# Scores of the first attention in groups of 32 dims: two products of 308 columns a step

## What was changed

The spread keys are now made for groups of 32 dims, that is 4 heads: in each group of 32 partitions, `kblk` holds the group's own 4 heads, 4 x 77 = 308 columns, a quarter of the width. A step's 8 heads are two products, each over 32 rows (partitions) and 308 columns, into one bank each. VectorE reads the maximum and the subtraction from two banks, 308 columns in each. VectorE makes the keys of the first batch in one operation ahead of the first queries, not in two around them. The buffer that is later used for other rows is given its own name, `held`, and the gate's logits move by 128 columns in their bank.

```diff
+RG = 32
+HG = RG // DH
+WG = HG * M
...
-CONST_PARTS = [("ident", P), ("headmask", H), ("blockmask", J * HH), ("before", P),
+CONST_PARTS = [("ident", P), ("headmask", HG), ("blockmask", J * HH), ("before", P),
...
-        kblk = sb("kblk", [P, B, H, M])
+        held = sb("held", [P, C * 2 * D])
+        kblk = held[:, 0:B * WG].rearrange("p (b h m) -> p b h m", b=B, h=HG)
...
-        logit = [b3[:, 256 + E * c:256 + E * (c + 1)] for c in range(C)]
+        logit = [b3[:, 384 + E * c:384 + E * (c + 1)] for c in range(C)]
...
-            pool.tensor_tensor(kblk[:, 1, :, :], kT[:, 1:2, :].broadcast_to([P, H, M]),
-                               cst("headmask").unsqueeze(2).broadcast_to([P, H, M]), ALU.mult
+            pool.tensor_tensor(kblk[:, 1, :, :], kT[:, 1:2, :].broadcast_to([P, HG, M]),
+                               cst("headmask").unsqueeze(2).broadcast_to([P, HG, M]), ALU.mult
...
-            for half in range(2):
-                some = slice(HH * half, HH * (half + 1))
-                if half == 0:
-                    queries(0, psO)
-                dve.tensor_tensor(kblk[:, 0, some, :], kT[:, 0:1, :].broadcast_to([P, HH, M]),
-                                  cst("headmask")[:, some].unsqueeze(2).broadcast_to([P, HH, M]), ALU.mult
-                                  ).then_inc(kblk_ready[0], 1)
+            dve.tensor_tensor(kblk[:, 0, :, :], kT[:, 0:1, :].broadcast_to([P, HG, M]),
+                              cst("headmask").unsqueeze(2).broadcast_to([P, HG, M]), ALU.mult
+                              ).then_inc(kblk_ready[0], 1)
+            queries(0, psO)
...
-                s = psS[g % 2][:, 0:W].rearrange("p (h m) -> p h m", h=HH)
+                s = psS[g % 2][:, :].rearrange("p (r f) -> p r f", r=2)[:, :, 0:WG].rearrange(
+                    "p r (h m) -> p r h m", m=M)
...
-                keys = kblk[:, b, HH * s:HH * (s + 1), :].rearrange("p h m -> p (h m)")
-                pe.matmul(psS[g % 2][:, 0:512], qT[:, P * c:P * (c + 1)], keys[:, 0:512], start=True, stop=True)
-                pe.matmul(psS[g % 2][:, 512:W], qT[:, P * c:P * (c + 1)], keys[:, 512:W], start=True, stop=True
-                          ).then_inc(s_ps, 1)
+                for i in range(2):
+                    dims = slice(RG * (2 * s + i), RG * (2 * s + i + 1))
+                    last = pe.matmul(psS[g % 2][:, 512 * i:512 * i + WG], qT[dims, P * c:P * (c + 1)],
+                                     kblk[dims, b, :, :].rearrange("p h m -> p (h m)"), start=True, stop=True)
+                last.then_inc(s_ps, 1)
...
-    parts["headmask"] = p // DH == np.arange(H)[None, :]
+    parts["headmask"] = p // DH % HG == np.arange(HG)[None, :]
```

More of the change, by code:

```diff
@@ L214, in two_blocks @@
         x3T = qT[:, :].rearrange("p (c t) -> p c t", c=C)
-        ybk = kblk[:, :, :, :].rearrange("p b h m -> p (b h m)")[:, 0:C * 2 * D].rearrange(
-            "p (c j d) -> p c j d", c=C, j=2)
+        ybk = held[:, :].rearrange("p (c j d) -> p c j d", c=C, j=2)
         x2 = wgu[:, 0:N].rearrange("p (c d) -> p c d", c=C)
@@ L688, in scores @@
             def scores(g):
-                s = psS[g % 2][:, 0:W].rearrange("p (h m) -> p h m", h=HH)
+                s = psS[g % 2][:, :].rearrange("p (r f) -> p r f", r=2)[:, :, 0:WG].rearrange(
+                    "p r (h m) -> p r h m", m=M)
+                top_of = smax[:, g % 2, :].rearrange("p (r h) -> p r h", r=2)
                 dve.wait_ge(s_ps, g + 1)
-                link(dve.tensor_reduce(smax[:, g % 2, :], s, AX.X, ALU.max))
+                link(dve.tensor_reduce(top_of, s, AX.X, ALU.max))
                 if g >= 9 and g % 2:
@@ L698, in scores @@
                     dve.wait_ge(pT_ps, g - 2)
-                dve.tensor_tensor(prob[:, g % 3, 0:W].rearrange("p (h m) -> p h m", h=HH), s,
-                                  smax[:, g % 2, :].unsqueeze(2).broadcast_to([P, HH, M]), ALU.subtract
+                dve.tensor_tensor(prob[:, g % 3, 0:W].rearrange("p (r h m) -> p r h m", r=2, h=HG), s,
+                                  top_of.unsqueeze(3).broadcast_to([P, 2, HG, M]), ALU.subtract
                                   ).then_inc(sub_ready, 1)
@@ L1426, in scores @@
                 if g == 1:
-                    pe.wait_ge(kblk_ready[0], 2)
                     pe.wait_ge(cvT_ready, B)
```

## What the kernel has to compute

```python
q = layer_norm(inputs_q) @ Wq + bq          # (2, 512, 128)
k = layer_norm(inputs_kv) @ Wk + bk         # (2, 77, 128)
v = layer_norm(inputs_kv) @ Wv + bv
q, k, v = (t.reshape(b, -1, 16, 8) for t in (q, k, v))
scores = jnp.einsum('bnhc,bmhc->bhnm', q, k) * 8 ** -0.5
probs = jax.nn.softmax(scores, axis=-1)
out = jnp.einsum('bhnm,bmhd->bnhd', probs, v).reshape(b, n, 128) @ Wo + bo
...
x = x + out
x = x + mixture_of_8_experts_top_2(layer_norm(x))
x = x + attention_without_weights(layer_norm(x), ctx, ctx)
x = x + mixture_of_8_experts_top_1(x)
```

## Where the time went without the edit

| | |
|---|---|
| time, median of 3 runs | 206.31 us (205.89 to 207.11) |
| profiled execution, its own time | 206.69 us |
| its span in the profile | 204.9 us |
| mean granted TensorE clock | 0.969 of full speed |
| busy: TensorE, VectorE, ScalarE, GpSimd | 184.4, 130.2, 109.4, 92.5 us |
| scores, 512 columns (L1434): records, mean of one | 32, 635 ns |
| scores, 104 columns (L1435): records, mean of one | 32, 264 ns |

### Its profile

One profiled execution on the slowest core, in us unless ns is written; L12 is line 12 of the kernel. 1 busy time (PEld: TensorE's weight loads), 2 busy tenths in 40 slices (PEclk: granted clock), 3 DMA queues, 4 the chain that ended last, 5 costly groups with the idle time before them and its releaser, 6 DMA issues.

```text
span 204.9 us, 4531 instructions
## 1 busy us (share of the span) xinstructions
PE 184.4 (90%) x1441; PEld 152.5 (74%) x1441; DVE 130.2 (64%) x529; ACT 109.4 (53%) x278; POOL 92.5 (45%) x114
## 2 busy tenths in 40 slices
PE   7597998999999979999999999989999989999830
PEld 3265876988889634799999999985886546998830
DVE  3768986777979586566787776641759884434210
ACT  2322473555556482478888888870165723564510
POOL 3690100222213314777777777531212227777650
PEclk9969999999999997999999999999999999999995
DMA  4999995000000000126995999503300333379300
GB/s 127 266 422 453 413 449 253 13 16 13 0 14 16 26 18 13 51 54 215 335 399 147 297 356 297 97 18 93 123 3 0 102 104 110 104 212 317 124 19 0
DMA packets 13135, 31.20 MB, mean 152 GB/s; under 512 B 2439, under 2 KB 6949, under 8 KB 12469
## 3 DMA queue, kind: packets, MB, share of 16 engines
q1 hardware_dynamic: 10773, 26.22, 35.9%
q0 software_dynamic: 2336, 4.66, 8.6%
HBM read 27.72 MB, written 3.67 MB: 153 GB/s over the span
## 4 chain that ended last, share of the span: by engine, by line
PE 64%; DVE 12%; DMA 7%; issue 7%; POOL 5%; ACT 1%; POOLq 1%; SPq 1%; DVEq 0%
PE psS L1600 10%; PE psO L1632 9%; PE psS L1434 6%; PE psT L1321 6%; PE psO L1460 5%; PE psT L1600 5%; DMA xs<-rows,token 3%; PE psT L1447 3%; POOL xs L519 2%; PE psT L1363 2%; POOL out L526 2%; PE psS L1691 2%; DVE smax L692 2%; PE psX L1583 2%; DMA x<-in_x 2%
## 5 line engine op out<-in xcount | busy, mean ns | idle before, releaser
L519 POOL DMA_INDIRECT xs<-rows,token x35 | 34.1, 973 | 23.2 <-issue 7.6
L479 POOL TENSOR_TENSOR rstd<-rstd,neghalf 128x1 f32<-128x1 f32 (+1 forms) x14 | 10.6, 759 | 62.4 <-DVE rstd L590 62.4
L1321 PE MATMUL psT<-idle_ones 128*128 128x512 bf16 x94 | 25.2, 415 | 1.0 <-POOL idle_ones L467 1.0
L526 POOL DMA_INDIRECT back<-vblk,dest x20 | 20.1, 1005 | 10.6 <-issue 5.9
L1184 ACT ACTIVATE prob<-prob 128x616 f32<-128x616 f32 x16 | 11.5, 717 | 15.0 <-DVE prob L699 14.9
L1321 PEld LDWEIGHTS psT<-idle_ones 128*128 128x128 bf16 x94 | 9.5, 105 | 11.7 <-issue 3.6
L1632 PE MATMUL psO<-over_w,xbo 128*128 128x128 f32 x128 | 17.1, 277 | 1.0 <-DVE vblk L974 1.0
L692 DVE TENSOR_REDUCE smax<-psS 128x8 f32<-128x616 f32 x16 | 12.8, 797 | 8.1 <-PE psS L1435 7.7
L1434 PE MATMUL psS<-kblk,qT 128*128 128x512 f32 x32 | 17.7, 635 | 0.0
L1460 PE MATMUL psO<-vblk,probT 128*128 128x18 f32 (+1 forms) x140 | 16.7, 260 | 0.0
L1460 PEld LDWEIGHTS psO<-vblk,probT 128*128 128x128 f32 x140 | 16.7, 192 | 0.0
(11 more groups left out here) (262 smaller groups left out, 435.7 us busy)
## 6 DMA issues: line engine op xcount, KB each, us to landing
over_w<-in_wgu SPq DMA_DIRECT2D x12, 412.0 KB, 4.3
over_w<-in_dw SPq DMA_DIRECT2D x12, 324.0 KB, 5.8
wgu<-in_wgu SPq DMA_DIRECT2D x2, 1648.0 KB, 11.1
dw<-in_dw SPq DMA_DIRECT2D x1, 2592.0 KB, 18.6
w<-in_w SPq DMA_DIRECT2D x1, 2576.0 KB, 27.9
w<-in_w SPq DMA_DIRECT2D x1, 2048.0 KB, 22.8
over_w<-in_w SPq DMA_DIRECT2D x4, 322.0 KB, 5.4
kblk<-back SPq DMA_DIRECT2D x8, 128.0 KB, 2.6
```

Source lines behind the costliest of these rows:

```text
L479: pool.tensor_tensor(r, r, neghalf[0:r.shape[0], 0:r.shape[1]], ALU.pow).then_inc(rstd_ready, 1)
L519: pool.indirect_dma_start(xs[t % RING][:, 0:width], None, source, bass.IndirectOffsetOnAxis(ap=token[l][:, t:t + 1], axis=0)).then_inc(gat ...
L526: pool.indirect_dma_start(target, bass.IndirectOffsetOnAxis(ap=dest[l][:, t:t + 1], axis=0), y[l][t % len(y[l])], None, bounds_check=targe ...
L1321: pe.matmul(bank[:, :].rearrange("p (k t) -> p k t", k=4), idle_ones[:, :], idle_ones[:, :].unsqueeze(1).broadcast_to([P, 4, P]), start=Tr ...
```

## Forecast, written ahead of the run

The prediction took TensorE to bound the first attention; 13 steps on the path saving 0.2 us each (0.28 from overlap less 0.08 for weight loads) made 2.6 us, from 206.3 to 203.7 us, range 199.8 to 207.2.

## On the chip

The edit cost 10.5% of the run time.

| | before | after |
|---|---|---|
| time, median | 206.32 us, 4 runs (205.89 to 207.11) | 233.36 us, 4 runs (227.55 to 239.35) |
| ratio, 95% interval | | 1.1046 (1.0978 to 1.1114) |
| profiled execution, its own time | 206.69 us | 238.25 us |
| its span in the profile | 204.9 us | 236.4 us |
| mean granted TensorE clock | 0.969 | 0.792 |

The kernel is slower by about a tenth. The ratio rests on the two shorter executions after, 227.55 and 228.46 us (mean granted clock 0.851 and 0.857), and the trace is of one of the longer ones, 238.25 us (0.792), so the trace shows more loss than the ratio counts.

The account below looks back on a forecast made before the run.

Parts of the forecast that it names:

- TensorE bounds the stage: Steady first attention, 44 to 50 us: TensorE busy for all 6.00 us, VectorE for 4.59, ScalarE for 3.28.
- Two products of 32 rows can run side by side: A step's scores: two products reading different rows and writing different banks may overlap, shortening 1.14 us to 0.86 or 0.57.
- staggered as I assumed: A step's scores: second half of the first product overlaps first half of the second, 0.86 us for 1.14, 0.28 saved.
- Weight loads and changes of rows cost 0.08 us a step: Each score step: weight loads no longer hide where row groups change, taking about 0.08 us off the 0.28 saved.
- 0.57 for complete overlap: A step's scores: with both products fully overlapped, two half products' time remains, 0.57 us for 1.14.
- 0.2 us gained a step: Each score step on the path: 0.28 us saved by overlap, less about 0.08 for weight loads.
- The narrower spread keys bring nearly nothing: Before the first scores: VectorE's 3.10 us falls well under 1, but keys were done at 12.78, scores start at 13.74.
- 13 steps x 0.2 = 2.6 us, and what follows moves up: First attention: some 13 of 16 score steps lie on the path, each saving 0.2 us; later work moves up too.
- The one way to a slower kernel that I named: Score steps: no overlap, and each change between 32 and 128 rows empties the array, 0.15 us a step.
- 208.3 us: Kernel time in the slower case, 206.3 + 13 x 0.15; slower by over 0.5% was given chance 0.18.

## Afterwards

### Why the prediction was wrong

The main cause of the measured outcome is TensorE's clock. In the traced execution of the changed kernel it is granted at half, 1.2 GHz and not 2.4, from 15 to 107 us, and the first attention is bound by TensorE, so nearly everything in it takes twice as long: two steps take 10.33 us for 6.1. In the two shorter executions, 227.55 and 228.46 us, the mean granted clock was 0.851 and 0.857; with the two levels alone that makes an estimated 67 and 65 us at half, where the kernel before (0.969) has 13. Half of the 53 us more, less the 13 x 0.27 = 3.5 us that the shorter scores save at full clock, is an estimated 23 us of loss; 21.7 were measured.

What brings the low clock is the 32 rows. With the scores put back to products over all 128 rows, and two banks and 308 columns kept, the kernel took 206.72 us, ratio 1.0003 (0.9941 to 1.0065), with the clock at 1.00 in the steady stage. With 32-row products and three idle 128-row products added to each step from the third on, it took 211.06 us, with the clock at 1.00 from 20.4 us through the stage: less than the 227.55 and 228.46 us without them, although it does 9 us more work. With 32 rows in the first batch alone, the clock was at half from 15.4 to 53.0 us and came back in the step in which the 128-row scores began.

Point by point:

- *TensorE bounds the stage.* Right: it is busy 6.00 of 6.00 us before and after. This is why a lower clock costs so much.
- *Two products of 32 rows can run side by side.* Right. At full clock four half products took 0.72 us; over all rows they take 1.04. In the trace of the changed kernel the first two start 6 ns apart and the next two follow together, so both products overlap fully, not staggered as I assumed. The Trainium skill, "TensorE: Matmul & The Clock Gate", section "Measured speedup vs the span model" of Part 3, has each further tile that runs beside the first cost about 4 ns of issue. The trace is near it with its 6 ns between the starts.
- *Weight loads and changes of rows cost 0.08 us a step.* Too small, and no row stood behind it: the overlapped scores took 0.72 us where I had 0.57 for complete overlap, and the operation behind them took 0.15 us more, together 0.30. The two errors, the overlap taken too small and this cost too, nearly cancel by luck: I took 0.2 us gained a step, and where the clock stayed full it was 1.14 - 0.57 - 0.30 = 0.27.
- *The narrower spread keys bring nearly nothing.* VectorE's time for the keys of the first batch fell from 3.10 to 0.48 us as foreseen. No run tried them alone; no gain of theirs shows anywhere.
- *13 steps x 0.2 = 2.6 us, and what follows moves up.* This is the step that failed. Every duration in it was read at a granted clock of 1.00, and the sum took that clock as given. By 32 rows instead of 128 the change also took away from the work that had kept the clock up, and no term stood for that; it cost 2.1 us a step where the clock was at half. The one way to a slower kernel that I named, products that do not overlap and 0.15 us a step for emptying the array, was of the wrong kind: the products do overlap. Its 208.3 us also lay outside my own range, which ended at 207.2.

What does not explain it: the two banks and the products of 308 columns (206.72 us with the rows put back); less time streaming columns (with both products in one group of rows, one behind the other, the clock was at half too, and the kernel took 254.27 us); the idle gap of TensorE near 15 us, ahead of the second values product (filled with idle products, the clock fell at 23.7 us and three of four executions took 226.6 to 233.9); and a clock that is lost once and never regained in this stage (with 32 rows in the first batch alone, it was regained).

What stays open: why the clock is sometimes held. With 32 rows in the second batch alone four executions took 203.28, 203.71, 212.95 and 222.17 us at a mean clock of 0.983, 0.979, 0.920 and 0.890, and with the gaps filled one of four took 201.69 at 0.982. So 32-row scores can run at full clock, and then the kernel is faster, as the sum had it. What decides between the two was not found. Groups of 64 rows were not tried, and no run tells the rows of the weight load from the rows of the product: both changed together.

### What to carry to other kernels

In this kernel products over 32 rows took TensorE's time but did less to keep its clock up than products over 128. Where TensorE bounds the stage, put the clock into the sum as a term of its own before you trade rows for overlap: 0.27 us a step was at stake here and 2.1 was lost. After such a change read the clock row of the page before anything else: when untouched operations have doubled, no change of order or overlap will explain it. Adding idle 128-row products is a quick test of whether the clock is what costs, even where it is no gain in the end (211.06 us against 206.18 before).

### What the runs showed of the hardware

- TensorE can be busy for 6.00 of 6.00 us by its records and still be granted 0.50 of its clock, for 92 us on end; in the first 72 of them 32-row scores are 1.33 us of a step of 5.2. With 32 rows in the first batch alone, the same columns over 128 rows brought the clock back to 1.00 within one step. The Trainium skill, "TensorE: Matmul & The Clock Gate", section "What's actually happening", has the clock gate set by how busy TensorE has been of late. In these traces the share of busy time alone does not tell the two cases apart: it is 6.00 of 6.00 us at 0.50 and at 1.00.
- The low clock also outlasted the 32-row products: in the changed kernel the last of them ended at 86.8 us, the clock rose at 107 us, and TensorE was busy for all 21.00 us from 86 to 107. Between lay products of 18 and 27 columns, turns, projections and a few idle products of 512 columns; it rose in a run of six idle products ahead of the routing.
- Going from 32 rows back to 128 cost the next operation 0.15 us at full clock (0.70 for 0.55).
